# A decoder layer on eight cores: other places for group 0's gate products, another order of the weight queue, and another chain for the step sizes

**Profile.** One profiled execution on the slowest core, in us unless ns is written; L12 is line 12 of the kernel. 1 busy time (PEld: TensorE's weight loads), 2 busy tenths in 40 slices (PEclk: granted clock), 3 DMA queues, 4 the chain that ended last, 5 costly groups with the idle time before them and its releaser, 6 DMA issues.

```text
span 258.8 us, 5454 instructions; the slowest of 8 cores (253.7 to 258.8 us)
## 1 busy us (share of the span) xinstructions
PE 244.2 (94%) x1945; PEld 182.3 (70%) x1945; DVE 201.5 (78%) x517; ACT 135.6 (52%) x284; POOL 136.9 (53%) x139
## 2 busy tenths in 40 slices
PE   4895996999999999999999999999999999997994
PEld 4680996895769596859687868876896679553432
DVE  3879399789769977897879796989699769977372
ACT  2574378446644674477447764577347634531021
POOL 6458164847473838382856287437745574540100
PEclk9998899899999999999999999999999999999999
DMA  6999999995999499959999999579986280034000
GB/s 136 328 335 332 329 342 313 307 302 215 306 269 316 89 336 308 294 129 298 346 296 268 324 301 335 203 194 335 314 256 197 56 316 7 0 92 153 0 0 23
DMA packets 17932, 60.18 MB, mean 233 GB/s; under 512 B 2513, under 2 KB 2898, under 8 KB 17650
## 3 DMA queue, kind: packets, MB, share of 16 engines
q1 hardware_dynamic: 17248, 59.00, 72.5%
q10 hardware_dynamic: 658, 0.84, 1.4%
HBM read 59.66 MB, written 0.16 MB: 231 GB/s over the span
## 4 chain that ended last, share of the span: by engine, by line
PE 86%; DMA 7%; SPq 2%; DVE 2%; issue 1%; ACT 1%; DVEq 0%; ACTq 0%
PE ps_p L745 14%; PE ps_p L746 13%; PE ps_p L747 13%; PE ps_g L901 10%; PE ps_o L943 10%; DMA gate_raw<-in_w_gate 7%; PE ps_t L859 6%; PE ps_s L877 4%; PE ps_d L889 3%; PE ps_p L788 2%; PE ps_t L836 2%; PE ps_o L958 1%; PE ps_t L911 1%; SPq L358 1%; PE ps_g L943 1%; DVE cacc L1153 1%
## 5 line engine op out<-in xcount | busy, mean ns | idle before, releaser
L462 POOL TENSOR_TENSOR w_lo<-hid_raw,w_hi 128x512 fp32r<-128x512 f32 x64 | 81.2, 1290 | 79.2 <-ACT w_hi L548 79.2
L1153 DVE SCALAR_TENSOR_TENSOR cacc<-ps_p,small,cacc 128x255 f32<-128x255 f32 (+2 forms) x240 | 92.3, 453 | 30.5 <-ACT cacc L583 29.7
L745 PE MATMUL ps_p<-h_hi,w_hi 128*128 128x256 f32 x288 | 86.0, 299 | 0.0
L746 PE MATMUL ps_p<-h_hi,w_lo 128*128 128x256 f32 x288 | 82.2, 285 | 0.0
L747 PE MATMUL ps_p<-h_lo,w_hi 128*128 128x256 f32 x288 | 82.0, 285 | 0.0
L583 ACT ACTIVATE cacc<-ps_p,small 128x256 f32<-128x256 f32 x80 | 39.2, 541 | 44.1 <-PE ps_p L747 43.6
L745 PEld LDWEIGHTS ps_p<-h_hi,w_hi 128*128 128x128 f32 x288 | 55.9, 194 | 2.2 <-DVE hid L1177 1.6
L746 PEld LDWEIGHTS ps_p<-h_hi,w_lo 128*128 128x128 f32 x288 | 56.0, 194 | 0.0
L747 PEld LDWEIGHTS ps_p<-h_lo,w_hi 128*128 128x128 f32 x288 | 55.9, 194 | 0.0
L591 ACT ACTIVATE ps_p<-cacc 128x512 f32<-128x512 f32 (+1 forms) x40 | 22.8, 570 | 47.7 <-DVE cacc L1153 47.7
L548 ACT ACTIVATE w_hi<-hid_raw 128x512 fp32r<-128x512 f32 x64 | 36.7, 625 | 0.0
(11 more groups left out here) (197 smaller groups left out, 277.9 us busy)
## 6 DMA issues: line engine op xcount, KB each, us to landing
hid_raw<-in_w_hid SPq DMA_DIRECT2D x32, 512.0 KB, 10.8
gate_raw<-in_w_gate SPq DMA_DIRECT2D x32, 512.0 KB, 7.7
wo_raw<-in_w_out SPq DMA_DIRECT2D x32, 512.0 KB, 6.5
bc_raw<-in_w_bc SPq DMA_DIRECT2D x7, 512.0 KB, 10.6
rows<-acs_rows SPq DMA_DIRECT2D x14, 128.0 KB, 10.2
ctx_raw<-in_ctx SPq DMA_DIRECT2D x1, 1024.0 KB, 12.2
wup<-in_w_up SPq DMA_DIRECT2D x1, 1024.0 KB, 12.2
bc_raw<-in_w_bc SPq DMA_DIRECT2D x2, 256.0 KB, 8.4
```

The lines of the kernel that those rows point to most:

```text
L462: nc.gpsimd.tensor_tensor(w_lo[:, n % WRING, :], raw_of(n)[0], w_hi[:, n % WRING, :].bitcast(F32), ALU.subtract).then_inc(w_lo_made, 1)
L745: nc.tensor.matmul(dst, hi, h_hi[:, k, :], start=first, stop=False)
L746: nc.tensor.matmul(dst, lo, h_hi[:, k, :], start=False, stop=False)
L1153: nc.vector.scalar_tensor_tensor(out=dst, in0=seen, scalar=conv_all[:, g, c, TAPS - 1 - j:TAPS - j], in1=dst, op0=ALU.mult, op1=ALU.add).t ...
```

**Starting point.**

- median of 3 runs: 258.48 us
- the profiled execution, its time: 260.51 us
- its span on the slowest core, core 0: 258.8 us
- spans of the 8 cores: 253.7 to 258.8 us
- granted TensorE clock, core 0; cores 2 and 5: 0.987; 1.000
- TensorE busy: 244.2 us (94%)
- VectorE, ScalarE, GpSimd busy: 201.5, 135.6, 136.9 us
- read from HBM: 59.66 MB
- chain that ended last: PE 86%, DMA 7% (`gate_raw<-in_w_gate`), SPq 2%, DVE 2%

**Task.**

```python
def attn(x):                      # x: layernorm of the input, 256 tokens per sequence, 512 wide
    h = x * rsqrt(mean(x * x) + EPS) * norm_w
    proj = h @ in_proj_w.T        # 8192 gate, 8192 hidden, 2 x 1024 B and C, 128 step sizes
    hBC = silu(causal_conv(proj[hidden, B, C], conv_w) + conv_b)
    dt = softplus(proj[dt] + dt_bias)
    A = -exp(A_log) * dt          # 128 heads of 64; 8 groups of 16 heads share B and C
    y = scan(hid * dt, A, B, C) + Dp * hid
    y = group_norm(y * silu(gate)) * gnorm_w
    return x + y @ out_proj_w.T
x = x + attn(layernorm(x))
x = x + fake_quant(layernorm(x)) @ fake_quant(ctx)
x = x + ffn(layernorm(x))         # W_up, and a rank-8 update of the expert that a router picks
```

**Patch.** Group 0's gate blocks are projected one behind slot 1, one behind slot 2 and two behind slot 5, where all four stood behind slot 1. The weight queue follows in its order: the step-size weights are now second in it (they stood in ScalarE's queue), the third and fourth gate block come behind slot 5's weights, and loads for groups 1 and 2 are placed anew. In the opening the scale of the normalization moves into the product that turns the input (a diagonal of scales in place of the identity). The series of the softplus has five terms with fitted coefficients instead of seven (two steps on VectorE fewer), and some ScalarE and VectorE instructions change places (`exp_a` and `neg_a`, `conv_half`, the high part of tile 1, `quant_scales`). The warm-up products ahead of the opening are 36, not 50.

```diff
@@ -27,7 +27,7 @@
...
 WARM_UP = 44
-FIRST_WARM_UP = 50
+FIRST_WARM_UP = 36
 SECOND_WARM_UP = 12
...
@@ -50,6 +50,7 @@
...
 MINUS = -1e30
+ATANH = (0.33333208142790355, 0.2001076362138231, 0.1400090260932672, 0.14005993539252168)
...
@@ -135,7 +136,8 @@
...
         ln = put("ln", [P, 2, D_MODEL])
-        hs = put("hs", [P, 2, D_MODEL])
+        xc = put("xc", [P, 2, D_MODEL])
+        rms_diag = put("rms_diag", [P, 2, P])
         wdt = put("wdt", [P, D_MODEL])
...
@@ -359,8 +361,11 @@
...
-                first = 0 if g == 0 else 4 * g + QRAW - 4
-                for n in range(first, min(4 * (g + 1) + QRAW - 4, 4 * GROUPS)):
+                first = 4 * g + QRAW - 4
+                wo_blocks(first, min(first + 4, 4 * GROUPS))
+
+            def wo_blocks(first, end):
+                for n in range(first, end):
...
@@ -373,39 +378,46 @@
...
             sp.dma_start(xt[:, 0], x_win[0:P]).then_inc(x_in[0], 16)
+            sp.dma_start(wdt[:], w_dt).then_inc(wdt_in, 16)
             sp.dma_start(bc_raw[:, 0, 0], w_bc[0, :, 0]).then_inc(bc_in[0], 16)
...
             load_hid(0, 1)
-            gate_blocks(0, KT // 2)
+            gate_blocks(0, 1)
             load_hid(0, 2)
-            gate_blocks(KT // 2, KT)
+            gate_blocks(1, KT // 2)
             load_hid(0, 3)
...
             load_bc(1)
+            gate_blocks(KT // 2, KT)
             load_hid(1, 0)
             load_hid(1, 1)
-            gate_blocks(KT, QRAW)
             load_hid(1, 2)
+            gate_blocks(KT, QRAW + 2)
             load_hid(1, 3)
-            load_gate(1)
-            load_wo(0)
+            load_bc(2)
+            wo_blocks(0, 2)
...
             load_rows(1)
+            wo_blocks(2, QRAW)
+            load_hid(2, 0)
+            gate_blocks(QRAW + 2, QRAW + KT)
+            load_hid(2, 1)
             for g in range(1, GROUPS + 1):
...
                     load_gate(g)
-                if has(g + 1):
+                if has(g + 1) and g > 1:
                     load_hid(g + 1, 0)
...
                 if has(g + 1):
-                    load_bc(g + 1)
+                    if g > 1:
+                        load_bc(g + 1)
                     load_hid(g + 1, 2)
...
@@ -532,7 +544,6 @@
...
             act.dma_start(small[:], small_tab).then_inc(small_in, 16)
-            act.dma_start(wdt[:], w_dt).then_inc(wdt_in, 16)
             act.dma_start(dead_row[:], dead_in).then_inc(dead_row_in, 16)
...
@@ -552,10 +563,12 @@
...
+            act.wait_ge(*pool_pre.until("ident"))
+            for b in range(2):
+                act.wait_ge(*pool_pre.until(f"scale{b}"))
+                act_pre.did(nc.scalar.activation(rms_diag[:, b, :], ident[:], ACT.Copy, scale=rms[:, b:b + 1]),
+                            f"diag{b}")
             act.wait_ge(small_in, 16)
-            act_pre.did(nc.scalar.activation(exp_a[:], alog, ACT.Exp), "exp_a")
-            act.wait_ge(*act_pre.until("exp_a"))
-            act_pre.did(nc.scalar.activation(neg_a[:], exp_a[:], ACT.Copy, scale=-1.0), "neg_a")
             act.wait_ge(*pe_pre.until("turn_h0"))
...
@@ -567,8 +580,6 @@
...
                             f"hhi{j}")
-            act_pre.did(nc.scalar.activation(conv_flat, conv_flat, ACT.Copy, scale=0.5), "conv_half")
-            high_part(1)
...
@@ -636,6 +647,8 @@
...
                 act_pre.did(nc.scalar.activation(ex, dt_abs[:], ACT.Exp, scale=-1.0), "ex")
+                high_part(1)
+                act_pre.did(nc.scalar.activation(conv_flat, conv_flat, ACT.Copy, scale=0.5), "conv_half")
                 high_part(2)
...
@@ -644,11 +657,15 @@
...
                 act.wait_ge(*act_pre.until("zsq"))
-                act_pre.did(nc.scalar.activation(poly[:], zsq, ACT.Copy, scale=1.0 / 13), "p13")
+                act_pre.did(nc.scalar.activation(poly[:], zsq, ACT.Copy, scale=ATANH[3]), "p4")
+                act_pre.did(nc.scalar.activation(exp_a[:], alog, ACT.Exp), "exp_a")
+                act.wait_ge(*act_pre.until("exp_a"))
+                act_pre.did(nc.scalar.activation(neg_a[:], exp_a[:], ACT.Copy, scale=-1.0), "neg_a")
...
                 act.wait_ge(*vec_pre.until("dt"))
+                act.wait_ge(*act_pre.until("neg_a"))
                 act_pre.did(nc.scalar.activation(ac_h[:], dt_h[:], ACT.Copy, scale=neg_a[:, 0:1]), "ac")
...
@@ -756,10 +773,12 @@
...
             for b in range(2):
-                pe.wait_ge(*vec_pre.until(f"hs{b}"))
+                pe.wait_ge(*vec_pre.until(f"xc{b}"))
+                pe.wait_ge(*act_pre.until(f"diag{b}"))
                 for k in range(KT):
                     at = (k % 2) * WIN + b * P
-                    ins = nc.tensor.transpose(ps_t[k // 2][:, at:at + P], hs[:, b, k * P:(k + 1) * P], ident[:])
+                    ins = nc.tensor.matmul(ps_t[k // 2][:, at:at + P], xc[:, b, k * P:(k + 1) * P], rms_diag[:, b, :],
+                                           start=True, stop=True)
                     if b and k % 2:
...
@@ -891,10 +910,10 @@
...
-            def project_gate(g):
+            def project_gate(g, parts=range(KT)):
                 past(pe, gate_made, g)
-                for k in range(KT):
+                for k in parts:
                     n = KT * g + k
...
@@ -976,6 +995,8 @@
...
                         project_out(g - 2)
+                    if c == 0:
+                        project_gate(c, range(KT // 2, KT))
                     if has(c):
...
@@ -997,9 +1018,10 @@
...
                 if k == 1:
-                    project_gate(g)
+                    project_gate(g, range(1))
                 if i == 2:
                     if g == 0:
+                        project_gate(g, range(1, KT // 2))
                         products_bc(g)
...
@@ -1115,11 +1137,10 @@
...
                                                     ALU.add), f"ms{b}")
+            for b in range(2):
+                vec_pre.did(nc.vector.tensor_scalar(xc[:, b, :], xt[:, b, :], mv[:, b, 0:1], None, ALU.subtract),
+                            f"xc{b}")
             vec_pre.did(nc.vector.tensor_scalar_add(var_e[:], mv[:, 1, 1:2], EPS), "var")
-            for b in range(2):
-                after(pool_pre, f"scale{b}")
-                vec_pre.did(nc.vector.tensor_scalar(hs[:, b, :], xt[:, b, :], mv[:, b, 0:1], rms[:, b:b + 1],
-                                                    ALU.subtract, ALU.mult), f"hs{b}")
             after(pool_pre, "rstd")
...
@@ -1128,7 +1149,6 @@
...
                                                     nw[:, k:k + 1], None, ALU.mult), f"hf{k}")
-            quant_scales()
             for j in range(2):
...
@@ -1294,12 +1314,12 @@
...
             def softplus_log():
-                after(act_pre, "p13")
-                for c in (11, 9, 7, 5, 3):
-                    if c == 9:
+                after(act_pre, "p4")
+                for c in (3, 2, 1):
+                    vec_pre.did(nc.vector.scalar_tensor_tensor(out=poly[:], in0=poly[:], scalar=ATANH[c - 1], in1=zsq,
+                                                               op0=ALU.add, op1=ALU.mult), f"p{c}")
+                    if c == 3:
                         silu(0)
-                    vec_pre.did(nc.vector.scalar_tensor_tensor(out=poly[:], in0=poly[:], scalar=1.0 / c, in1=zsq,
-                                                               op0=ALU.add, op1=ALU.mult), f"p{c}")
                     after(vec_pre, f"p{c}")
...
@@ -1406,6 +1426,8 @@
...
                         keep_hid(g, 0, DUO0)
+                if i == 3 and g == 1:
+                    quant_scales()
                 if i == 3 and has(g):
...
                         after(act_pre, "tab_f2")
```

More of the change, by code:

```diff
@@ L242, in decoder_program @@
         vec_pre = Steps(sem("vec_pre"), (
-            "stats0", "aggr0", "ms0", "stats1", "aggr1", "ms1", "var", "hs0", "hs1", "ln1",
+            "stats0", "aggr0", "ms0", "stats1", "aggr1", "ms1", "xc0", "xc1", "var", "ln1",
             "hf2", "hf3", "hlo0", "hlo1",
-            "ex2", "recip", "z", "p11", "p9", "p7", "p5", "p3", "log1p",
+            "ex2", "recip", "z", "p3", "p2", "p1", "log1p",
             "dt", "acs_old", "acs_own", "f0", "f1"))
         act_pre = Steps(sem("act_pre"), (
-            "warm", "exp_a", "neg_a", "hf0", "hf1", "hhi0", "hhi1", "conv_half", "abs", "ex", "dtx", "zsq", "p13",
-            "ac", "dt_twice", "fex", "acs_twice", "eacs_twice", "tab_f0", "tab_f1", "tab_f2", "tab_c0", "tab_c1", "tab_c2", "tab_c3", "tab_c4", "tab_c5"))
+            "warm", "diag0", "diag1", "hf0", "hf1", "hhi0", "hhi1", "abs", "ex", "conv_half", "dtx", "zsq", "p4",
+            "exp_a", "neg_a", "ac", "dt_twice", "fex", "acs_twice", "eacs_twice", "tab_f0", "tab_f1", "tab_f2", "tab_c0", "tab_c1", "tab_c2", "tab_c3", "tab_c4", "tab_c5"))
         pe_pre = Steps(sem("pe_pre"), ("turn_h0", "turn_h1", "dt", "rows", "tables"))
```

**After the run.** Run time went down by 0.72%.

| | before | after |
|---|---|---|
| median of 17 runs each | 258.61 us | 256.60 us |
| ratio after / before, 95% interval | | 0.9928 [0.9909, 0.9946] |
| slowest core, median of its span | 256.7 us (21 runs) | 254.55 us (14 runs) |
| all cores, median span | 254.8 us | 252.4 us |
| profiled execution, slowest core | 258.8 us (core 0) | 254.3 us (core 1) |

The changed kernel is 0.7% faster, 1.9 us by the ratio, where 5 us were forecast. In some executions of every kernel here two or more cores ran at a reduced clock (0.81 from about 150 us on, where one was profiled); they are left out of the ratios and spans, and so are two executions of the changed kernel in which one core took 257.5 and 257.9 us.

A forecast was written before the change was run, and what follows sets the result against it. TensorE, busy 244 of 258.8 us, bounds the kernel; 2.7 + 1.9 us of waiting and up to 3.4 us of low clock offer some 8 us, VectorE passes about 5: 258.5 to 253.5 us, range 250.5 to 257.0.

The forecast's parts named there:

- That slot 2 can start earlier and both holes close: Group 0: slot 2 starts near 20 us, about 6 us earlier; TensorE's 2.7 and 1.9 us waits behind slots 1 and 5 go.
- That VectorE leaves room for a shift of 5 us: From 24 us: VectorE's idle 4.3 us plus two saved series steps bound the shift at about 5 us.
- The two saved series steps of 0.44 us: Softplus series on VectorE: two steps fewer, 0.44 us each, added to VectorE's room for the shift.
- The low clock: Two 8 us stretches, from 24 and 40 us, average clock 0.79: each costs 1.7 us of work, up to 3.4 offered.
- The opening's 0.5 us from step-size weights landing sooner: Opening, ahead of the slots: step-size weights landing sooner may add 0.5 us of gain.
- The other side: Hole moves to slot 3 or 5, clock falls longer, group 1 weights late: about 260 us; slower by over 1%, chance 0.05.

**Why the forecast of 5 us gave 2.**

**The main cause.** The time fell by 1.9 us, the sum of a gain and a loss at the slowest core. The gain comes from the gate blocks' new places together with VectorE's shorter chain: the median over all cores fell by 2.4 us (254.8 to 252.4 us), and the slowest core also keeps its clock. The loss comes from a cut that the forecast passed over: the warm-up in front of the opening has 36 products instead of 50. On seven of the eight profiled cores those 36 ran wholly at half clock (4.02 us), so the turn of the input on TensorE begins before the full clock is there. On core 1 it took 3.75 us where the other cores took 2.04 to 2.96, and the core ended 1.9 us behind a core that had started its turn at the same moment. With the 50 products put back and all else of the change kept, the slowest core fell from 254.55 to 253.1 us and the ratio from 0.9928 to 0.9861 [0.9817, 0.9904], 3.6 us below the kernel before. So of the 3.1 us that are missing from the forecast of 5, 1.7 are this constant, a term that the forecast put at nothing without a reason; the other 1.4 are the size of the shift, below.

**That slot 2 can start earlier and both holes close: right.** It was said that slot 2 could start near 20 us, that the waits of 2.7 us for gate blocks and of 1.9 us behind slot 5 would go, and that the two moved blocks would fill the second hole. On core 2, a usual one, slot 2 starts at 19.86 us, no gate wait is left, and the hole is 0.2 us with 1.94 us of gate products in its place.

**That VectorE leaves room for a shift of 5 us: wrong, and this is the step of the sum that failed.** The forecast let VectorE bound the shift, but took its room from the 3.67 us of busy time in 24 to 32 us on core 0. That idleness was a shadow of this core's own late slot 2. On core 2 of the same execution VectorE was busy for 7.66 of those 8 us. With its 0.34 us of idle time and the two saved series steps the same sum gives 1.2 us; measured between slots 0 and 3 were 1.3. VectorE's chain from the step sizes through the series, the convolution of slot 1 and its silu decides when slot 3 starts: on core 2 it begins 0.7 us sooner (13.83 against 14.54 us) and is 0.9 us shorter, and slot 3 comes 1.8 us sooner. With the gate blocks and the queue changed and nothing else, slot 2 started 2.4 us sooner, slot 3 0.2 us sooner behind a new wait of 1.0 us for VectorE, and the time was the same, 0.9986 [0.9942, 1.0029].

**The two saved series steps of 0.44 us: named rightly, weighed wrongly.** They stood as an addition to the room, 0.9 of 5 us. They are a large part of the gain: with the seven-term series back (and 50 warm-up products) the way from slot 0 to slot 3 grew from 12.23 to 13.14 us, and the ratio was 0.9902 against 0.9861, from two runs. The two parts need each other. The gate split alone brought nothing clear of noise, and the changed kernel with the gates put back was slower than before, 1.0064 [1.0028, 1.0099].

**The low clock: right in kind, too large in size.** The forecast offered two half-clock stretches of 1.7 us of work each, and 2.7 us of gate wait, from core 0 of one execution, whose 258.8 us lie 2.1 us above the median of the slowest core. On the other seven cores of that profile the gate wait was 0 to 1.1 us. But one such stretch is usual: in 21 runs of the kernel before 62 of 168 cores had a mean clock of 0.993 or less, and the slowest core was one of them in 18 of the 21. A mean of 0.993 over 257 us is 3.6 us at half clock, 1.8 us of work, by estimate. The forecast said that the slowest core sheds this if the hole stays short, and that came true: 1 of 112 cores of the changed kernel has it, against 44 of 72 with the gates put back, where three of eight profiled cores fell to 0.57 to 0.65 in 42 to 46 us, behind the hole of 1.9 us. With 50 warm-up products the slowest core is only 0.5 us behind a usual one, where it was 1.9 us behind before.

**The opening's 0.5 us from step-size weights landing sooner: right in size on a usual core** (slot 0 at 12.70 against 13.22 us), but a net of several effects. TensorE's waits for transfers of ScalarE's queue are gone: on core 2 it had waited for 0.2 us for a mask row and for 0.7 us for the step-size weights, and seven of the eight cores had such waits, up to 1.7 us. The turn starts 1.2 us sooner on core 2 (7.08 against 8.24 us), because the warm-up in front of it is shorter. It then takes 16 passes, 2.0 us or more, where the transposes took 8 and 1.04 us. With the old turn usual cores are 0.45 us faster at equal warm-up (252.15 against 252.6), with no difference in the time. What the new place of the step-size weights is worth by itself, no run separates.

**The other side** (the hole moves to slot 3, weights come late): the wait did move to slot 3 when the gates were split alone, but there it only cost the gain; weights of group 1 weren't late on any profiled core of the changed kernel.

**How near the number came.** 256.6 us lies within the range of 250.5 to 257.0 and the direction was right, but not for the reason given: a shift less than half as large on a usual core, a low clock shed at the slowest, and a loss in the warm-up that no term stood for.

The Trainium skill, "TensorE: Matmul & The Clock Gate", part on the PE-mode transpose, says that transposes do not count as busy time for the clock in the way that products do. One run fits: with the transposes put back and 36 warm-up products, the slowest core rose to 255.7 us and one core had the granted clock at 0.51 from 10 to 17 us. With 50 products ahead of the same transposes no profiled core had it, and the transposes themselves ran at full clock, 8 in 1.04 us. Whether the kind of instruction or the pauses between the two halves of the transposes did it, no run here tells.

Open are also why of four cores that paused in front of the turn, for 0.78, 0.83, 0.84 and 1.70 us, only the one with 0.83 ran it at half clock, and what the changed places of the ScalarE and VectorE instructions bring by themselves.

**What to carry to other kernels.**

Before idle time of one engine is counted as gain, look at a core that is undisturbed, and ask which chains end at the next common point: two of nearly equal length have to be shortened together, and each alone shows little. Judge the warm-up by the slowest core and not by a usual one, since the time is that of the slowest: here 14 more products cost usual cores 0.2 us, and the lack of them cost the time 1.7. The pace of the last warm-up products in the timeline tells whether the full clock has come before the real work. Where a product replaces a transpose, count the passes in the profile (16 where 8 were) before calling it free.

**What the hardware showed that was not expected.**

- After 36 warm-up products a pause of TensorE of 0.8 us went with half clock on one core and not on others: cores 1, 3 and 6 of the changed kernel paused for 0.83, 0.78 and 0.84 us in front of the same products; core 1 ran the next 16 passes in 3.75 us, the other two in 2.04. Core 4, after 1.70 us, took 2.04 too.
- A hole of 1.9 us behind slot 5 was followed by half clock on some cores of one execution and not on others: with the gates put back three of eight fell to 0.57 to 0.65 in 42 to 46 us, and core 2, after the same hole, stayed at 1.00.
- A float32 product with a 128x128 diagonal is recorded as two passes for every 128 columns, a float32 transpose of the same size as one: 16 in 2.04 us against 8 in 1.04 us, at the same clock.
- The page's granted clock can miss this: for core 1 it reads 1.00 from the start, though the warm-up ran at half pace and the turn took nearly twice its time up to about 12 us. The time of one pass is the surer sign.
